# Two-layer graph network: three of ten attention tiles masked by accumulating transfers, half of the zeroing moved, one load earlier

### What does this kernel compute?

```python
def gat_layer(x, W, a_src, a_dst, b, src, dst, heads, ...):   # 1250 nodes, 20000 edges
    h = (x @ W).reshape(n, heads, out_ch)
    e = leaky_relu((h * a_src).sum(-1)[src] + (h * a_dst).sum(-1)[dst], 0.2)
    ex = exp(e - segment_max(e, dst)[dst])
    alpha = ex / (segment_sum(ex, dst)[dst] + 1e-16)
    return segment_sum(alpha[:, :, None] * h[src], dst)       # joined over the heads, + b

xn = layernorm(x)
x = x + gat(relu(gat(xn, 8 heads, 128)), 1 head, 768) + performer(xn)
x = x + routed_experts(layernorm(x))
xn = layernorm(x)
x = x + gat(elu(gat(xn, 8 heads, 96)), 1 head, 768) + performer(xn)
return x + ternary_ffn(layernorm(x))
```

### Which lines change?

The arrays' zeroing is split: the norm stage clears the first array only, and the scatter on GpSimd, at the start of the performer stage, clears the second. `proj_stage` loads its second activation tile ahead of the weights. `gat_project_stage` turns the last tile's counts inside its loop (three turns instead of two at steps 4 and 7), and for tiles 1, 4 and 7 writes ln(max(count, 1)) + (-3e38 where the count is 0) to HBM. `gat_attend_stage` gets these three tiles added to the exponent by transfers that GpSimd issues; ScalarE then writes their exponentials straight to the weights. The multiplication by counts, and with it the clip at 1, remains for the seven other tiles. Exponents are built three tiles ahead, and ScalarE takes each logged tile after its successor.

```diff
+LOGGED = (1, 4, 7)
+PLAIN = tuple(t for t in range(NT) if t not in LOGGED)
...
-    def clear(self, pool):
-        for flat in self.adj_flat:
+    def clear(self, pool, flats):
+        for flat in flats:
...
     def add(self, pool):
         edges, added, sets = self.edges, self.added, len(self.edges.adj_flat)
+        edges.clear(pool, edges.adj_flat[1:])
         pool.wait_ge(edges.cleared, edges.cleared_n)
...
-                edges.clear(pool)
+                edges.clear(pool, edges.adj_flat[0:1])
...
                 load_a(0)
+                load_a(1)
                 for kb in range(KB):
                     load_w(kb)
-                load_a(1)
...
+        due, halves = [[]], iter(range(2 * NT))
+        for t in range(1, NT):
+            due.append([next(halves) for _ in range(3 if t in (4, 7) else 2)])
...
                         move_rows(pool, edges.counts_d[s * TP:(s + 1) * TP, :], counts[:], counts_st)
+                        if s in LOGGED:
+                            n = LOGGED.index(s)
+                            pool.wait_ge(log_ready, n + 1)
+                            move_rows(pool, edges.logs_d[n], adj[:, s % slots, 1, :], log_st)
+                            if s + slots < NT:
+                                pool.wait_ge(log_st, 32 * n + 32)
...
+                    if s in LOGGED:
+                        act.wait_ge(at_least_one, LOGGED.index(s) + 1)
+                        act.activation(adj[:, s % slots, 1, :], adj[:, s % slots, 1, :], ACT.Ln).then_inc(logged, 1)
...
+                    if s in LOGGED:
+                        dve.wait_ge(summed, s + 1)
+                        dve.tensor_scalar(adj[:, s % slots, 1, :], adj[:, s % slots, 0, :], 1.0, None,
+                                          ALU.max).then_inc(at_least_one, 1)
+
+                def logs(n):
+
+                    s = LOGGED[n]
+                    absent = prod[:].rearrange("p r n -> p (r n)")[:, 0:N]
+                    dve.tensor_scalar(absent, adj[:, s % slots, 0, :], 0.0, NEG, ALU.is_equal, ALU.mult).then_inc(absent_set, 1)
+                    dve.wait_ge(absent_set, n + 1)
+                    dve.wait_ge(logged, n + 1)
+                    dve.tensor_tensor(adj[:, s % slots, 1, :], adj[:, s % slots, 1, :], absent, ALU.add).then_inc(log_ready, 1)
+                    dve.wait_ge(log_ready, n + 1)
...
-    RING = NT // 2
+    RING, LEAD = NT // 2, 3
+    np_, nl = len(PLAIN), len(LOGGED)
+    exp_order = [0, 2, 1, 3, 5, 4, 6, 8, 7, 9]
...
+            @block.gpsimd
+            def _(pool):
+                def mask(hd):
+                    for n, s in enumerate(LOGGED):
+                        pool.wait_ge(u_done, hd * NT + s + 1)
+                        for r0, r1 in ((0, ROWS), (ROWS, TP)):
+                            pool.dma_start(e[r0:r1, s % RING, :], logs_d[n, r0:r1, :], accum_op=ALU.add).then_inc(masked[n], 16)
+
+                for hd in range(heads):
+                    mask(hd)
...
-                    for s in range(NT):
-                        act.wait_ge(u_done, hd * NT + s + 1)
-                        act.activation(e[:, s % RING, :], e[:, s % RING, :], ACT.Exp,
-                                       bias=a_s02[:, bass.ds(hd, 1), s]).then_inc(e_done, 1)
...
+                    for k, s in enumerate(exp_order):
+                        if s in LOGGED:
+                            act.wait_ge(masked[LOGGED.index(s)], hd * 32 + 32)
+                            act.wait_ge(p_used, hd * NT + s + 1)
+                            act.activation(p[:, s, :], e[:, s % RING, :], ACT.Exp,
+                                           bias=a_s02[:, bass.ds(hd, 1), s]).then_inc(p_logged, 1)
+                        else:
+                            act.wait_ge(u_done, hd * NT + s + 1)
+                            act.activation(e[:, s % RING, :], e[:, s % RING, :], ACT.Exp,
+                                           bias=a_s02[:, bass.ds(hd, 1), s]).then_inc(e_done, 1)
...
-                        if s + 2 < NT and not late:
-                            larger(hd, u, s + 2)
-                        elif more and not late:
-                            larger(hd + 1, 1 - u, s + 2 - NT)
-                        dve.wait_ge(e_done, hd * NT + s + 1)
-                        dve.wait_ge(p_used, hd * NT + s + 1)
-                        dve.scalar_tensor_tensor(out=p[:, s, :], in0=e[:, s % RING, :], scalar=1.0, in1=adj[:, s, :],
-                                                 op0=ALU.min, op1=ALU.mult).then_inc(p_done, 1)
...
+                        if not begin:
+                            ahead_of(hd, u, s + LEAD, more)
+                        if s not in LOGGED:
+                            dve.wait_ge(e_done, hd * np_ + PLAIN.index(s) + 1)
+                            dve.wait_ge(p_used, hd * NT + s + 1)
+                            dve.scalar_tensor_tensor(out=p[:, s, :], in0=e[:, s % RING, :], scalar=1.0, in1=adj[:, s, :],
+                                                     op0=ALU.min, op1=ALU.mult).then_inc(p_done, 1)
```

More of the change, by code:

```diff
@@ L1574, with __init__ @@
     SLOTS = 3
-    def __init__(self, adj_d, mask_d, counts_d):
-        self.adj_d, self.mask_d, self.counts_d = adj_d, mask_d, counts_d
+    def __init__(self, adj_d, mask_d, counts_d, logs_d):
+        self.adj_d, self.mask_d, self.counts_d, self.logs_d = adj_d, mask_d, counts_d, logs_d
 def gat_project_stage(nc, name, ident, x_d, k, act_kind, bias_d, w_d, heads, width, asrc_d, adst_d, h, a_s, a_d, rows_d,
@@ L1623, in gat_project_stage @@
                 "summed", "counted", "counts_st", "mask_kept", "mask_st"))
+            at_least_one, logged, absent_set, log_ready, log_st = (S.sem(s) for s in (
+                "at_least_one", "logged", "absent_set", "log_ready", "log_st"))
+        due, halves = [[]], iter(range(2 * NT))
+        for t in range(1, NT):
+            due.append([next(halves) for _ in range(3 if t in (4, 7) else 2)])
         turns = [("x", 0), ("x", 1)]
@@ L1627, in gat_project_stage @@
             turns += [("x", t + 1)] if t + 1 < NT else []
-            turns += [("m", 2 * t - 2), ("m", 2 * t - 1)] if edges is not None else []
-        turns += [("m", 2 * NT - 2), ("m", 2 * NT - 1)] if edges is not None else []
+            turns += [("m", q) for q in due[t]] if edges is not None else []
         nth = {turn: n for n, turn in enumerate(turns)}
@@ L1708, in _ @@
                     pool.wait_ge(counts_st, 32 * NT)
+                    pool.wait_ge(log_st, 32 * len(LOGGED))
             @block.tensor
@@ L1765, in _ @@
                         if edges is not None and t:
-                            turn_counts(2 * t - 2 + c)
+                            for q in (due[t][1:] if c else due[t][0:1]):
+                                turn_counts(q)
                 if edges is not None:
-                    turn_counts(2 * NT - 2)
-                    turn_counts(2 * NT - 1)
                     pe.wait_ge(mask_kept, 2 * NT)
@@ L1918, in _ @@
                 dve.wait_ge(att_ld, 64)
+                pending = []
+                log_after = {next(t for t in range(NT) if 2 * s in due[t]): n for n, s in enumerate(LOGGED)}
                 for t in range(NT):
@@ L1925, in _ @@
                         low(t)
-                    if edges is not None and t >= 2:
-                        keep_mask(2 * t - 4)
+                    if edges is not None and pending:
+                        keep_mask(pending.pop(0))
                     if t >= 2:
@@ L1931, in _ @@
                     if edges is not None and t:
-                        add_counts(t - 1)
-                        if t >= 2:
-                            keep_mask(2 * t - 3)
+                        if t - 1 in log_after:
+                            logs(log_after[t - 1])
+                        for q in due[t]:
+                            if q % 2 == 0:
+                                add_counts(q // 2)
+                        for q in pending:
+                            keep_mask(q)
+                        pending = list(due[t])
+                        if len(pending) > 2:
+                            keep_mask(pending.pop(0))
                     if ternary is not None and t == 4:
@@ L1938, in _ @@
                         ternary_round(t - 6)
[L1939 to L1942, removed]
                 terms(NT - 2)
                 if edges is not None:
-                    keep_mask(2 * NT - 2)
-                    keep_mask(2 * NT - 1)
+                    for q in pending:
+                        keep_mask(q)
                 terms(NT - 1)
@@ L2028, in head, with gat_attend_stage @@
         self.finish(dve, hd, u)
-def gat_attend_stage(nc, name, adj, heads, width, a_s08, a_s02, shift_d, out_d, h_d, ahead, first=None, late=None):
+def gat_attend_stage(nc, name, adj, heads, width, a_s08, a_s02, shift_d, out_d, h_d, ahead, logs_d, first=None, late=None):
     per = width
@@ L2056, in gat_attend_stage @@
```

(56 more changed lines are left out.)

### What did one profiled run look like?

One profiled execution on the slowest core, in us unless ns is written; L12 is line 12 of the kernel. 1 busy time (PEld: TensorE's weight loads), 2 busy tenths in 40 slices (PEclk: granted clock), 3 DMA queues, 4 the chain that ended last, 5 costly groups with the idle time before them and its releaser, 6 DMA issues. The chain is left out here.

```text
span 3401.4 us, 50787 instructions
## 1 busy us (share of the span) xinstructions
PE 2869.5 (84%) x17896; PEld 2528.3 (74%) x17896; DVE 2332.3 (69%) x4168; ACT 1460.6 (43%) x2436; POOL 530.0 (16%) x358
## 2 busy tenths in 40 slices
PE   1999997877999997887997599878999977887795
PEld 1999996766888997777896233247999977777794
DVE  4765642856842544998664888657788868998775
ACT  3464652222112332554243577521556522554345
POOL 2677783220000000000002300000000022000000
PEclk9999998988999998999998699979999988998897
DMA  8433326684213554523131311253311068213301
GB/s 263 84 51 57 47 22 155 215 206 111 67 44 87 174 165 118 140 67 84 29 75 48 80 42 43 55 165 119 77 41 51 23 174 224 76 46 79 85 21 47
DMA packets 254534, 319.48 MB, mean 94 GB/s; under 512 B 98467, under 2 KB 176804, under 8 KB 254206
## 3 DMA queue, kind: packets, MB, share of 16 engines
q1 hardware_dynamic: 176574, 272.11, 29.8%
q0 software_dynamic: 77760, 44.83, 6.5%
HBM read 236.35 MB, written 79.53 MB: 93 GB/s over the span
## 5 line engine op out<-in xcount | busy, mean ns | idle before, releaser
L210 POOL DMA_INDIRECT adj_d<-edge_val,edge_off x160 | 336.3, 2102 | 150.8 <-DMA adj_d<-edge_val,edge_off 59.2
L3274 DVE TENSOR_TENSOR expert_wgel<-expert_gel,expert_wps 128x417 f32<-128x417 f32 (+1 forms) x384 | 202.8, 584 | 57.0 <-PE expert_wps L3199 47.3
L2185 PE MATMUL gat00att_ops<-gat00att_h,gat00att_p 125*125 x1600 | 198.8, 280 | 50.4 <-DVE gat00att_p L2159 50.4
L2185 PE MATMUL gat10att_ops<-gat10att_h,gat10att_p 125*125 x1600 | 195.9, 279 | 47.1 <-DVE gat10att_p L2159 47.1
L2185 PEld LDWEIGHTS gat00att_ops<-gat00att_h,gat00att_p 125*125 125x125 f32 x1600 | 184.7, 190 | 64.6 <-issue 64.5
L2185 PEld LDWEIGHTS gat10att_ops<-gat10att_h,gat10att_p 125*125 125x125 f32 x1600 | 184.0, 192 | 59.1 <-issue 59.1
L3246 ACT ACTIVATE expert_gel<-expert_hps 128x417 f32<-128x417 f32 (+1 forms) x384 | 193.8, 519 | 63.7 <-DVE expert_wgel L3274 52.3
L596 PE MATMUL perf_wide<-y_lo,perf_qk_hi 128*128 128x416 f32 (+1 forms) x432 | 155.5, 360 | 44.6 <-DVE perf_qk_lo L780 44.0
L734 ACT ACTIVATE xn_room<-perf_wide,perf_lnm 125x384 f32<-125x384 f32 (+2 forms) x228 | 114.2, 622 | 158.5 <-PE perf_wide L620 85.6
L1358 PE MATMUL fc_ps<-y_lo,fc_w_hi 128*128 128x512 f32 (+1 forms) x432 | 154.6, 358 | 21.4 <-DVE fc_w_lo L1400 21.4
L1511 PE MATMUL fc_ops<-fc_w_hi,fc_x_lo 128*125 128x384 f32 x480 | 163.7, 341 | 7.1 <-DVE fc_w_lo L1563 7.1
(11 more groups left out here) (503 smaller groups left out, 8281.1 us busy)
## 6 DMA issues: line engine op xcount, KB each, us to landing
fc_w<-in_L_mix_fc_w SPq DMA_DIRECT2D x96, 384.0 KB
adj_d<-edge_zero POOLq DMA_DIRECT2D x22, 546.9 KB, 28.0
gat00proj_adj<-adj_d POOLq DMA_DIRECT2D x20, 546.9 KB, 8.2
edge_keys<-keys_d SPq DMA_DIRECT2D x20, 437.5 KB
gat00att_sh<-shift_d SPq DMA_DIRECT2D x16, 546.9 KB
sh<-shift_d SPq DMA_DIRECT2D x16, 546.9 KB
perf_w<-in_L_mix_qkv_w SPq DMA_DIRECT2D x18, 384.0 KB
perf_w<-in_L_mix_W_qkv SPq DMA_DIRECT2D x18, 384.0 KB
```

The costliest lines, as they stand in the source:

```text
L210: edges.nc.gpsimd.indirect_dma_start(out=edges.adj_flat[u].rearrange("(n a) -> n a", a=1), out_offset=bass.IndirectOffsetOnAxis(ap=edges.o ...
L2185: ins = pe.matmul(ops[0:TP, u, b, t * w:(t + 1) * w], p[:, s, (t0 + t) * TP:(t0 + t + 1) * TP], h[:, s, bass.ds(hd, 1), :], start=(s == 0 ...
L3274: dve.tensor_tensor(wgel[:, q % W, 0:cn], gel[:, q % 3, 0:cn], wps[:, q % 3, 0:cn], ALU.mult).then_inc(wgel_done, 1)
```

### How fast was the old version?

| | before |
|---|---|
| device time, median of 3 | 3404.73 us (3403.36 to 3406.1) |
| the profiled execution: its own time, span | 3403.53 us, 3401.4 us |
| TensorE / VectorE / ScalarE / GpSimd busy | 84% / 69% / 43% / 16% |
| mean granted TensorE clock | 0.93 |
| first attention stage, first to last exponent tile | 1347.2 to 1571.9 us |
| second attention stage, the same | 2858.0 to 3080.8 us |

### What did the forecast say?

VectorE was taken to set the pace in both attention stages, with TensorE the limit after the change. Terms -44 + 8 - 16 - 8 + 5 = -55 us gave 3350 us, range 3305 to 3398 us.

### Faster or slower?

Change in run time: -0.8%.

| | before | changed |
|---|---|---|
| device time, median (range) | 3404.05 us (3396.18 to 3406.1, 4 runs) | 3373.09 us (3370.34 to 3377.93, 4 runs) |
| ratio to before | | 0.992 (95% interval 0.9907 to 0.9932) |
| the profiled execution: its own time, span | 3403.53 us, 3401.4 us | 3377.93 us, 3376.1 us |

The change took 31 us off, 24 us less than the sum of the prediction, and inside its range. The four sizes of the sum were off in both directions. The table follows the two profiled executions through the program; times are starts unless it says otherwise.

A forecast was written before the change was run, and what follows sets the result against it.

The forecast's parts named there:

- The four sizes of the sum: Attention stages -44 us with +8 us at their starts, zeroes -16 us, earlier loads -8 us, making logarithms +5 us.
- Two attention stages: Three of ten masking passes leave VectorE, TensorE limits near 2.48 us per tile: 22 us less per stage, 44 for two.
- the contention at their start: At each attention stage's start the transfers compete with loads of weights and projected rows: 8 us more for both stages.
- the 6 us of landing per stage: Attention stages: 22 us taken instead of 28, because an accumulating transfer must land before its exponential.
- The zeroes: Performer's start: half the clears now follow the norm stage's barrier, so about 16 us of the 29.2 us wait goes.
- Making the logarithms: Nearly full GAT projection stage: three more VectorE passes on each of three tiles, and held-up buffers, lose 5 us.
- the buffers held by the stores: Stage making the logarithms: held-up buffers, counted with the added VectorE passes in the 5 us lost.
- The earlier load: Projection stages: second activation tile ahead of the weights cuts TensorE's 22.5 us wait, perhaps 8 us less over two stages.
- The other side: Attention: accumulating transfers taking 16 us stall three times 4 us in 16 heads, 192 us, about 3515 us; slower 0.11.

### Why was the prediction right in its direction and range, and wrong in its sizes?

The forecast was 55 us less, and 31 us came. The main cause of the measured gain is the split of the zeroing, which let the stage behind it start 22.7 us earlier. With the clears put back, the kernel with all the rest of the change took 0.999 (0.9976 to 1.0003) of the time before, against 0.992 (0.9907 to 0.9932) for the whole change. With the clears split, but no logarithms and the attention stages of before, it took 0.9948 (0.993 to 0.9967): about two thirds of the gain. The attention stages did become 11 and 16 us shorter, but the stage that makes their logarithms became 21.6 us longer, and the two nearly cancel. The steps that failed in size are these two: the price of the transfers at the start of the attention stages, and the price of making the logarithms.

1. *Two attention stages, forecast 44 us less, minus 8 us for the contention at their start.* The mechanism was right in the main: VectorE was the limit, and with three of ten masking passes gone TensorE and VectorE are almost equal. Per tile the steady stretch went from 2.85 to 2.51 us (2.48 was forecast). The forecast's 2.46 us of TensorE per tile go with the 56.1 tiles that 1122 products make, not with its 56.5; this changes nothing. But VectorE did not fall to the forecast 2.40 us, and TensorE did not become the limit: without the transfers VectorE was still busy 119.8 of 120 us, at 2.45 us per tile, and with them TensorE waited 11.5 of 150 us for ScalarE's exponentials of the logged tiles. Without the transfers the two stages are 26.5 and 27.8 us shorter than before, which is the 28 us per stage that the prediction had as its upper bound. The step that was mis-sized is the price of the transfers: 15.3 and 11.9 us, 27 us together, where the 6 us of landing per stage and the 8 us at the starts made 20. Net 27 us came instead of 36, in the profiled execution; in two others with the same attention stages, those with the clears put back and with the old order of turns, it was 18.8 and 22.5 us.

2. *Where that price lies.* Mostly at the start, not in the steady state: in 48 us from the first products on 228 were done with the transfers and 330 without, in the second stage 248 and 360. The profile page's median of 6.9 us to landing hides two values. The same view for stretches of the first attention stage, first those from 1346 to 1400 us, then those from 1400 to 1550 us:

```profile
gat00att_e<-logs_d POOLq DMA_DIRECT2D x5, 546.9 KB, 9.8
```

```profile
gat00att_e<-logs_d POOLq DMA_DIRECT2D x18, 546.9 KB, 6.6
```

While the stage's own loads keep the DMA engines full (share 1.04), a transfer lands in about 10 us. The forecast had taken that for the time that the order of the work leaves it, but at the start nothing else fills it, and the exponentials behind the transfers wait up to 10.0 us. The loads suffer too: VectorE could begin the second head's exponents 35.0 us after the first head's, where it took 27.3 us both before and in the kernel without the transfers. TensorE's granted clock in 1352 to 1400 us averaged 0.78 of the higher level, 2.4 GHz, against 0.94 in the like stretch without the transfers; it had waited in gaps of up to 19 us there.

3. *The zeroes, forecast 16 us less.* Right, and low: 22.7 us at the performer's start, 18.7 us at the start of the GAT projection stage. The forecast took about half of the 29.2 us that VectorE waited; the bytes still under way fit better. Of the 12.5 MB of clears 7.05 MB were moved after 54 us, when the norm stage's last VectorE pass began; with half of the clears (6.25 MB) put off, 0.63 MB were moved from there to the next stage's start. As a share of the 29.2 us, 6.25 of 7.05 MB would be 25.9 us, an estimate. The second array's clears hold the scatter for 18.3 us after the barrier, but the scatter's first transfer is issued at 88.7 us instead of 93.3 us and its last at 513.1 us instead of 527.2 us.

4. *Making the logarithms, forecast 5 us more.* This step failed: the stage became 21.6 us longer, 14.7 us of it by the logarithms, as it took 143.2 us with the new order of turns but no logarithms and 157.9 us with both. The prediction counted three passes on VectorE for each logged tile and set them against the idle time left in a "nearly full" stage. VectorE was idle there, busy 92.2 of 136.3 us before, but not where the passes came. It works in order, and each step of the stage is a chain: it turns out the low part of the activations, TensorE multiplies and turns counts, VectorE takes the mask from the turn and only then goes on. In the step compared, the two passes put into this chain (0.81 and 1.46 us) made it 2.35 us longer, 13.92 instead of 11.57 us. The passes were 0.81, 0.81 and 1.46 us, 9.2 us for three tiles; with the logarithm on ScalarE, also in order (1.25 us, and 1.28 us for loading its table once), and the waits they cause, making them cost 15 us; how the 5 to 6 us beyond VectorE's own passes divide is not shown. With the passes alone the stage took 159.8 us, with the stores alone 143.4 us, with neither 143.2 us: the buffers held by the stores, which the prediction named as a second reason, cost nothing that shows.

5. *The order of the mask's turns, not in the forecast.* Having the last tile's turns inside the loop did not shorten the stage's end: from the last count turn to the next stage's first work it took 21.4 us instead of 20.2 us. SyncE's queue sets that end: it issues the stores of the mask only behind its last store of projected rows, and its last store goes out at 688.4 us, when VectorE and ScalarE have been done for about 10 us. From the first of them to the next stage's first load it took 20.2 us before, 19.6 us changed, and 19.0 to 21.2 us in the other profiled executions. The lines are those of the kernel before, then of the changed one:

```profile
670.42 0.94 SPq L100 DMA_DIRECT2D mask_d<-gat00proj_mask  x1
...
690.60 0.33 SPq L100 DMA_DIRECT2D proj_a<-attn_d  x1
```

```profile
673.88 0.94 SPq L102 DMA_DIRECT2D mask_d<-gat00proj_mask  x1
...
693.49 0.33 SPq L102 DMA_DIRECT2D proj_a<-attn_d  x1
```

The new order puts a third turn behind the products of two steps, and VectorE, in order, waits for turns six times and 13.3 us instead of three times and 4.5 us. With the old order, and the logarithms kept, the stage was 6.3 us shorter.

6. *The earlier load, forecast 8 us less over two stages.* In the first proj_stage (the projection of the performer's output) 2.3 us came of it: 113.9 us from its first work to the next stage's first weight part, 116.2 us before. The six other profiled executions with the earlier load took 109.5 to 111.6 us, so it is 2 to 7 us. TensorE still waits 20.5 us for activation tiles (22.5 us before), and the first weight block is taken up later, 7.1 us after the stage's first work instead of 5.7 us. In the second proj_stage nothing came of it: from TensorE's first turn there to the second attention stage's first exponent tile it took 104.0 us, and 103.9 us before.

7. *The other side, slow transfers.* The prediction gave 16 us to landing as the condition for a slower kernel, at about 3515 us. The transfers took 5.5 to 12.0 us, and stayed under it. Its sum does not come out: the 192 us of stalls on top of the forecast 3350 us would be 3542 us, and 16 us are 6 us over the 10 us that it allowed, not 4.

The sum by the profiled executions: -18.7 to the start of the GAT projection, +21.6 in it, -2.3 and -1.1 up to the attention, -11.2, +0.7, -15.9 and +1.6 behind, together -25.3 us; the median over four runs fell by 31 us, as the profiled one was the slowest of the four.

### What carries over to other kernels?

Work that is moved out of a stage has to be paid where it is made: see whether the engine there is one link of a chain with another engine, where its idle time may lie at other places than the new passes; here each pass cost at least its full length. A wait in which all engines stood still behind a barrier while the DMA engines were full was the cheapest gain here: look for which transfers of such a stage can be issued after it, and price it by the bytes still under way. Before shortening a stage's last link, see which queue ends the stage. Price a transfer that a stage waits for at the landing time under that stage's own loads, not at the median of the whole program.

### What did the runs show that was not expected?

An accumulating transfer of 547 KB into SBUF landed about as fast as a plain load of that size: 6.9 and 7.2 us against 8.3 us. What differed was the issue: on GpSimd it took 0.98 us on average (0.84 to 1.16), where plain loads took 0.51 to 0.54 us (medians). The Trainium skill, page "DMA: Bandwidth & Descriptors", section "SWDGE vs HWDGE vs iDMA", says that per-element accumulation is possible only on transfers issued from GpSimd; here all were issued there, and no run tries another engine.

On VectorE the two passes with one tensor operand (maximum with 1; compare and multiply by constants) took 0.81 us for 125 x 1250 float32 values, and the one with two tensor operands 1.46 us. The Trainium skill, page "VectorE: DVE Perf Modes", section "Mode 2×_2P — use both read ports for one tensor", states that the first kind can run at twice the rate and the second can't; the trace agrees, with a ratio of 1.8.
